# The maximum pass of a two-attention kernel may run two head groups ahead of the scores

### Which function is being tuned?

```python
x = x + layernorm(attention1(layernorm(x)))      # 16 heads of 64, keys and values from a latent of 32, causal
x = x + layernorm(block(layernorm(x)))           # block: second attention and a mixture of experts

# attention1: scores = q k^T / sqrt(64), masked, softmax, values, output projection
# block:
h = layernorm(x) * g1 + b1
q, k, v = split(h @ Wqkv)                        # 16 heads of 8
q, k = rope(q), rope(k)
x = x + softmax(causal(q k^T / sqrt(8))) v @ Wproj
h2 = layernorm(x) * g2 + b2
gates = softmax(h2 @ Wgate)                      # 8 experts, top 2, capacity 1024 slots each
x + sum of the two chosen experts' (gelu(h2 @ W1 + b1) @ W2 + b2) * gate
```

### What was edited?

The constant AHEAD replaces the 1 in the condition under which the model may place a maximum item: group g is allowed while g is at most the scores' group plus 2, and its operands are loaded by the model's clock. The model's estimate of the time from the last issue of a first-attention group's loads to their landing goes from 2500 to 6000 ns (the estimate for the second attention's loads, in `load`, stays at 2500). No instruction, buffer or semaphore wait is added or taken away by the text of the change; the list that the model lays is another.

```diff
@@ -38,6 +38,7 @@
 QUADS = 12
+AHEAD = 2
 FIRST2 = BATCH * GROUPS
@@ -286,7 +287,7 @@
         elif kind == "queries":
             done = self.on_tile("queries", g, None, 1300, 2500, ready)
             self.sp = max(self.sp, done) + LOADS1 * 430
-            self.loaded[g] = self.sp + 2500
+            self.loaded[g] = self.sp + 6000
@@ -321,7 +322,7 @@
         g = self.item // len(self.items)
-        if g < ALL and g <= score_g + 1 and g in self.loaded:
+        if g < ALL and g <= score_g + AHEAD and g in self.loaded:
             found.append((max(tile, self.loaded[g]), 0 if self.dve < self.pe + 1200 else 2.5, "max", 0))
```

### What does the profiler show before the change?

The page is one execution under the profiler, slowest core; times in us unless marked ns, Lnnn a source line. Parts: engine busy times, 40 slices in busy tenths (PEclk is TensorE's granted clock), DMA queues, the critical chain, the costliest instruction groups (busy, mean ns, idle before and its releaser), DMA issues. The chain is left out here.

```text
span 1776.9 us, 27968 instructions
## 1 busy us (share of the span) xinstructions
PE 1536.4 (86%) x9809; PEld 889.4 (50%) x9809; DVE 1167.9 (66%) x3512; ACT 794.3 (45%) x1601; POOL 357.2 (20%) x469
## 2 busy tenths in 40 slices
PE   4889999999999999999999998999999898349920
PEld 3544555554554545555564555555555554338820
DVE  3675666768667666767568888786887773413326
ACT  1115454454535544455545664545456456013312
POOL 1001111012111211013221131132114114225532
PEclk9569999999999999999998998989899989569965
DMA  3311212012212031011010033010011000114441
GB/s 84 71 37 25 45 28 46 19 37 69 52 37 50 2 107 42 23 37 68 20 42 26 25 150 126 20 35 28 20 28 44 19 2 9 34 31 126 121 108 47
DMA packets 69413, 86.16 MB, mean 48 GB/s; under 512 B 12954, under 2 KB 54953, under 8 KB 68760
## 3 DMA queue, kind: packets, MB, share of 16 engines
q1 hardware_dynamic: 65176, 79.07, 16.9%
q0 software_dynamic: 4096, 5.30, 0.9%
HBM read 31.72 MB, written 29.43 MB: 34 GB/s over the span
## 5 line engine op out<-in xcount | busy, mean ns | idle before, releaser
L1475 DVE CUSTOM_DVE_ANT_0 tile_ps<-tile_ps,late_key 128x128 f32<-128x128 f32 (+7 forms) x1024 | 757.6, 780 | 275.6 <-PE tile_ps L1096 269.4
L923 ACT ACTIVATE probs<-score_ps 128x512 f32<-128x512 f32 (+2 forms) x1280 | 643.9, 557 | 557.1 <-PE score_ps L1118 546.5
L703 POOL TENSOR_SCALAR_AFFINE_SELECT probs<-probs 128x512 f32<-128x512 f32 x256 | 163.0, 638 | 1000.3 <-ACT probs L923 999.5
L1118 PE MATMUL score_ps<-stack,latent 98*128 98x512 f32 (+2 forms) x768 | 252.5, 393 | 12.8 <-ACT probs L923 8.1
L1096 PE MATMUL tile_ps<-stack,q_all 96*128 96x512 f32 (+2 forms) x768 | 238.0, 401 | 19.3 <-DVE max_of L1475 16.4
L1096 PE MATMUL tile_ps<-latent,stack 96*128 96x512 f32 (+2 forms) x768 | 230.9, 394 | 14.8 <-DVE max_of L1475 9.4
L1118 PE MATMUL score_ps<-q_all,stack 104*128 104x512 f32 (+2 forms) x768 | 222.8, 382 | 3.9 <-DMA q_all<-max_rows 3.0
L1096 PEld LDWEIGHTS tile_ps<-stack,q_all 96*128 96x128 f32 x768 | 133.1, 203 | 134.1 <-DVE max_of L1475 93.2
L1118 PEld LDWEIGHTS score_ps<-stack,latent 98*128 98x128 f32 x768 | 130.2, 189 | 117.2 <-issue 49.2
L1096 PEld LDWEIGHTS tile_ps<-latent,stack 96*128 96x128 f32 x768 | 126.4, 198 | 116.4 <-DVE max_of L1475 86.4
L1118 PEld LDWEIGHTS score_ps<-q_all,stack 104*128 104x128 f32 x768 | 133.0, 197 | 80.8 <-ACT probs L923 56.7
(11 more groups left out here) (164 smaller groups left out, 1212.8 us busy)
## 6 DMA issues: line engine op xcount, KB each, us to landing
stack<-q_high SPq DMA_DIRECT2D x128, 128.0 KB
stack<-q_low SPq DMA_DIRECT2D x64, 128.0 KB
q_all<-q_scratch SPq DMA_DIRECT2D x48, 128.0 KB
stack<-k_scratch SPq DMA_DIRECT2D x192, 32.0 KB
expert_in<-slots_in SPq DMA_DIRECT2D x8, 516.0 KB, 5.8
q_scratch<-products SPq DMA_DIRECT2D x8, 512.0 KB, 3.5
slots_in<-attended SPq DMA_DIRECT2D x2, 2048.0 KB, 8.7
token_out<-attended SPq DMA_DIRECT2D x2, 2048.0 KB, 18.2
```

What stands on the lines that cost most here:

```text
L703: pool.affine_select(out=part, in_=part, compare_op=ALU.is_ge, fill=0.0, base=0, pattern=[[0, GROUP], [1, P]], channel_multiplier=-1).then ...
L923: act.activation(out, scores, ACT.Exp, scale=KDIM ** -0.5 if s.g < FIRST2 else HD2 ** -0.5).then_inc(probs_ready, 1)
L1118: last = pe.matmul(bank[:, at:at + BANK - start], keys_of(s.g, h + k, ROWS2, slice(P * kb, P * (kb + 1))), queries_of(s.g, h + k, ROWS2, s ...
L1475: ins = dve.tensor_tensor_reduce(row, row, late_key[:, SEQ - keys:], 1.0, MASKED, ALU.add, ALU.max, max_of[:, h, qb:qb + 1])
```

### How fast was the old version?

| | |
|---|---|
| median of 3 runs | 1778.24 us |
| the profiled execution's own time | 1778.63 us |
| its span in the trace | 1776.9 us |
| mean granted TensorE clock | 0.915 |
| TensorE (PE) busy | 1536.4 us, 86% |
| VectorE (DVE) busy | 1167.9 us, 66% |
| ScalarE (ACT) busy | 794.3 us, 45% |
| GpSimd (POOL) busy | 357.2 us, 20% |

### What happened to the run time?

New time over old: 0.9949, so faster.

The kernel with the change takes 1769.3 us (median of 8 runs, 1766.36 to 1773.36) against 1778.26 us before (8 runs, 1773.01 to 1781.33): a ratio of 0.9949, 95% interval 0.9933 to 0.9965. The profiled execution has a span of 1765.0 us where the one before had 1776.9.

A forecast was written before the change was run, and what follows sets the result against it. TensorE was taken to hold both attentions (busy 193.48 and 185.27 of 200 us). Recovering 9 us of idle time plus 2.5 us at the end gave 1778.2 - 11.5, about 1767 us, range 1751 to 1781.

The forecast's parts named there:

- Only idle time and the clock can be won: Whole kernel: the change only reorders the list and removes no instruction, so only TensorE's idle time and clock can gain.
- 9 us of idle time come back, plus 2.5 us at the end: From 1000 to 1400 us, 9 of 14 us recoverable TensorE idle time return; 2.5 us more at the last group's rows.
- The hold costs little in the first attention: First attention: maxima wait for the previous group's last score, but TensorE has scores and values to do in that gap.
- the opposite scenario: Maxima fill VectorE's gaps, normalisation and routing finish later, TensorE waits or drops its clock: 1788 us; chance of slower 0.15.
- A pass that runs ahead evens out the second attention, and the maximum products' waits for a tile get shorter: Second attention: early maxima even out VectorE's normalisation and routing stretches; 23.1 us of maximum products' waits for a tile can shorten.
- The longer estimate only keeps a stall from arising: The longer landing estimate places a freshly loaded group's first products later, only preventing a stall; no size given.

### Why the forecast of 1767 us held, and why its reasons held only in part

The change lets the static list place the maximum pass two head groups ahead of the scores and lengthens the model's landing estimate for the first attention's loads; 1767 us was forecast (1751 to 1781), 1769.3 was measured, 0.51% less than before.

**The main cause.** The order of instructions in the second attention came out better: 586.3 us from the first attention's last value product (called the border below) to its own, against 616.1 us. This paid for a first attention that became 17.8 us longer (848.9 against 831.1). The gain stays with that list: with the first attention laid without the lead up to score group 8 and the second attention step for step as in the change, it took 587.3 us again and the kernel 1761.5 us (ratio 0.9905), while with the lead in the first attention alone, and the old second list behind it, it took 617.1 us and the kernel 1790.8 us (1.0075).

**What the 29.8 us are made of.** Three terms. 16 maximum items, 32 products, now run before the border; the kernel with the lead in the first attention alone, which moves none of them, has TensorE busy for 6.2 us less in the first attention than the change has (799.7 against 805.9), so they are worth about 6. TensorE's idle time in the second attention fell by 7.6 us (41.7 to 34.1). The rest, some 16 us, is the clock: busy time fell by 22.2 us in all, and the granted clock summed over windows of at most 10 us gives 51 us at 1.2 GHz where there were 82, and half of the difference is 15 us. The Trainium skill, in "TensorE: Matmul & The Clock Gate", says that the clock gate has been seen at a full and a half level only (section "What's actually happening"). It works out the penalty as the throttled time times one minus the ratio of 1.2 to 2.4 GHz (section "HAM oscillation — how this bites in real kernels"). The trace agrees: over both attentions, where the work is the same, the time at half clock fell by 18 us (from 135 to 117) and the busy time by 9.6 us, about half of it.

**What is different in that list.** TensorE's waits, at its maximum products, until VectorE has reduced a tile fell from 16.4 us (31 waits) to 8.1 us (19 waits) in the second attention. That is as much as all of the idle time won there (7.6 us). Of the eleven kernels three have 8.1 to 8.5 us of these waits and a second attention of 586 to 589 us at 51 to 58 us of half clock; the one with the lead from score group 12 on has 11.5 us, 605.2 us and 82 us; the other seven have 14.6 to 20.1 us, 610 to 619 us and 75 to 103 us. So the list with few such waits is also the one that keeps its clock. Which of the two brings the other is not shown. The scheduling model's own clock, which has one speed for TensorE, already had this stage at 546 us for the change and 570 us before; the three lists for which it says 546 are the three short ones.

**"Only idle time and the clock can be won": right.** There are 9809 matmuls before and after; over both attentions the idle time gave 2.4 us and the busy time 9.6 us.

**"9 us of idle time come back, plus 2.5 us at the end": the right total from the wrong term.** The 9 us were to come from 1000 to 1400 us, where TensorE idled for 27.3 us; there it still idles for 26.5 us, and for 27.3 us in the 400 us that lie as far behind the border as those did before. In the second attention as a whole idle time fell by 7.6 us, won in its first 109 us (6.3 to 2.3 us) and at its end (8.0 to 4.4 us), where the wait for the last group's rows was. So the size was nearly right for the stage and wrong for the stretch that it was read from. But the first attention's rose by 5.2 us. Had the clock stayed as it was, the sum would have been 1776 us, an estimate from the 2.4 us. The forecast had named the clock among the things that can be won and as a risk, but gave it no term; it turned out to be the larger part of the gain. That the total came within 3 us of the measurement is luck.

**"The hold costs little in the first attention": right, and one step short.** It did not say that taking the hold away has a price. With the lead in the first attention alone that stage took 844.0 us instead of 831.1. Half of these 12.9 us is idle time (6.5 us), 4.3 us of it up to 200 us, where the lead is built up, VectorE works 9 us more and TensorE issued 604 matmuls instead of 652. The other half is busy time (6.4 us): at three places TensorE waits 2.2 us to turn the maxima (6.7 us in all), because VectorE is splitting a later group's queries, and each time 3.4 us at 1.2 GHz follow, 10.2 us in all, which by half make 5.1 us. The kernel before has no time at 1.2 GHz between 200 and 888 us. The change has the same three waits, with the same fall behind each (at 327.3, 528.7 and 730.1 us). This is the place to which a part of the opposite scenario, VectorE's steps finishing later and TensorE waiting for them or dropping its clock, came true.

**"A pass that runs ahead evens out the second attention, and the maximum products' waits for a tile get shorter": the waits did, by half in that stage (16.4 to 8.1 us); that the lead does it is not shown.** With the lead in the second attention alone the stage took 616.5 us and the kernel 1777.4 (ratio 0.9990, 0.9973 to 1.0008). With the lead from score group 14 on, two groups ahead of the border, the stage took 618.9 us, with the lead only up to group 15 it took 612.3 us, and with the lead from group 12 on, which moves as many items over the border as the change, 605.2 us. None of the parts brings the gain, and a near neighbour of the whole brings a fraction. The lead is what led the model to this list; it is not by itself what makes the list fast.

**"The longer estimate only keeps a stall from arising": right in kind, and here is its size.** Alone it changes no step of the list. Together with the lead, at 3000 ns instead of 6000, TensorE waited 9.4 us in 8 waits for operands that had not landed, the first attention was 4.9 us longer, and the kernel took 1772.4 us (0.9971, 0.9953 to 0.9988). The difference of 3 us to the change is not clear of the intervals.

**How much of this is the lead at all.** Two lists without any lead, laid anew by setting one constant of the model from 100 to 95 and to 110 ns, took 1772.7 us (0.9968, 0.9951 to 0.9986) and 1771.3 us (0.9956, 0.9940 to 0.9971). So lists of this kernel scatter by at least 0.4% for no reason that the change speaks of, and 0.51% alone would prove nothing about it. What speaks for more than scatter is that its second attention, at 586 to 589 us in three kernels, lies apart from all eight others (605.2 to 619.0 us), and that with a cheaper first attention the kernel comes to 0.9905. What stays open is whether the few waits for VectorE are what keeps TensorE's clock up in that list, and what about the lists laid anew made them faster.

**Where the clock falls.** The change's list still has such a place. Timeline of PE of the kernel after, and windows in it (PE, PEld, DVE, ACT, POOL, PEclk, DMA, GB/s):

```profile
1282.31 0.62 PE L1097 MATMUL tile_ps<-stack,q_all 96*128 96x512 f32 x2 [0.71 <-DVE max_rows L1494]
1283.24 2.08 PE L1097 MATMUL tile_ps<-stack,q_all 96*128 96x512 f32 x4 [0.31 <-DVE max_of L1476]
1286.31 1.94 PE L1219 MATMUL tile_ps<-ident,late 128*128 128x128 f32 x8 [0.99 <-DVE max_of L1476]
1287.90 1.10 PE L1097 MATMUL tile_ps<-stack,q_all 96*128 96x512 f32 x2
1290.72 3.56 PE L1230 MATMUL tile_ps<-late 128*128 128x8 f32 x16 [1.73 <-DVE max_of L1476]
...
1296.30 0.95 PE L1097 MATMUL tile_ps<-stack,q_all 96*128 96x512 f32 x2
...
1302.90 0.63 PE L1097 MATMUL tile_ps<-stack,q_all 96*128 96x512 f32 x2
```

```profile
1272.80:1283.00 10.20, 8.80 (x61) 4.30 (x59) 10.17 (x31) 4.23 (x10) 2.60 (x4) 1.00 0.10 28
1283.00:1300.10 17.10, 14.14 (x45) 11.59 (x46) 10.40 (x20) 3.56 (x8) 0.64 (x1) 0.50 0.13 32
1300.10:1310.00 9.90, 9.90 (x70) 6.14 (x68) 8.93 (x38) 7.01 (x15) 1.85 (x3) 1.00 0.00 1
```

The clock falls at 1283.0 us, while TensorE waits for VectorE between maximum products (0.71 and 0.31 us) and VectorE is busy without a break (10.17 of the 10.2 us before). It stays at 0.50, which is 1.2 GHz, while turns and small products of the routing (L1219, L1230) alternate with waits of 0.99 and 1.73 us, and is back at 1300.1 us. The same pair of maximum products takes 0.95 us at 1296.30 and 0.63 us at 1302.90. The waits are short, yet the products behind them run slow. This shows what stood next to a fall, not what caused it.

### What carries over to other kernels?

Judge a change to a static scheduler against a few lists laid anew without it, by a nudge of some constant: here two such lists gained 0.32% and 0.44%, against the change's 0.51%. Cut the span at points that both traces have and set idle time and busy time apart in each stage; a gain in one stage (29.8 us) and a loss in another (17.8 us) can then be kept and undone apart, which here made 0.9949 into 0.9905. And a greater lead has a price when it is built up: build it as late as it is needed.

### What was not expected of the hardware?

The same second-attention list took 586.3, 588.8 and 587.3 us in three kernels whose first attentions ended at 908.9, 913.8 and 903.7 us, and its clock falls come back wherever it starts: 51, 58 and 51 us at 1.2 GHz in all, and the longest stretch, 17.1 us, begins 374, 377 and 374 us behind the first attention's last value product. The first attention was less steady: one and the same list took 831.1, 830.9 and 827.2 us in three profiled executions.

With TensorE busy for 93 to 94% of the second attention, its granted clock still stood at 1.2 GHz for 51 to 103 us of roughly 600. Half of that difference, 26 us, is more than twice the widest difference in idle time among the eleven kernels (34.1 to 44.5 us).
